# A history of LSTM states filled by DMA in the states' own order, and read with a stride by the feed-forward part

## The diff under test

The copy HI leaves DVE. SP instead issues one transfer for each chunk, which puts both f16 parts into hist in the order they have (time then batch, 512 bytes for each partition, part and half of the features). The first LSTM step that overwrites an hs buffer waits for the transfer that reads it. The down matmuls of the feed-forward part read hist with a stride of 16 elements (32 bytes). hs_f is kept with time innermost, so that the two sums over time read neighbouring elements, and the LSTM step writes and reads it with a stride of 64 bytes. The store of the adapters, which lie in hist during the setup, is split in two, and the loop on SP is unrolled by two.

```diff
-        hist = sb("hist", [P, 2, KC, B, T], F16)
+        hist = sb("hist", [P, 2, KC, T // LT, LT * B], F16)
...
-        hs_f = sb("hs_f", [P, 2, LT, KC, B])
+        hs_f = sb("hs_f", [P, 2, KC, B, LT])
...
-            28: [("SM",)], 29: [("HI",)], 34: [("MX", 8), ("MX", 9), ("AC", 1)], 35: [("MX", 10), ("MX", 11)],
+            28: [("SM",)], 34: [("MX", 8), ("MX", 9), ("AC", 1)], 35: [("MX", 10), ("MX", 11)],
...
+            def history(r, par):
+
+                sp.wait_ge(s_h, LT * r + LT + 1)
+                dst = hist[:, :, :, bass.ds(r, 1), :].rearrange("p n c h t -> p (n c h) t")
+                sp.dma_start(dst, hs[:, 1 - par].rearrange("p n c t b -> p (n c) (t b)")).then_inc(s_hist, 16)
...
-            def transfers(moe, cut, late, res, b):
+            def transfers(moe, cut, late, res, b, par):
...
                 if moe:
                     expert_load(b, 1)
+                if res:
+                    history(b - 3, par)
                 if cut:
                     expert_load(b + 1, 0)
...
-            sp.dma_start(adapters.bitcast(I32), hist_flat[:, 0:EF * EB].bitcast(I32)).then_inc(s_rd, 16)
+            half = EF * EB // 4
+            for k, done in enumerate((s_rd, s_hist)):
+                sp.dma_start(adapters.bitcast(I32)[:, half * k:half * (k + 1)],
+                             hist_flat[:, 2 * half * k:2 * half * (k + 1)].bitcast(I32)).then_inc(done, 16)
...
-            with sp.Fori(3, B - 1) as b:
-                transfers(True, True, True, True, b)
-            transfers(True, False, True, True, B - 1)
+            with sp.Fori(0, (B - 4) // 2) as i:
+                transfers(True, True, True, True, 2 * i + 3, 1)
+                transfers(True, True, True, True, 2 * i + 4, 0)
+            transfers(True, False, True, True, B - 1, 1)
...
+            by_batch = hist[:].rearrange("p n c h (t b) -> p n c (h t) b", b=B)
...
-                            rhs = hist[:, hp, c, bass.ds(2 * i + n, 1), :].rearrange("p o t -> p (o t)")
+                            rhs = by_batch[:, hp, c, :, bass.ds(2 * i + n, 1)].rearrange("p t o -> p (t o)")
                             ins = mm(banks[n][0:R, 0:T], down[wp][:, c, :], rhs, start=(k == 0 and c == 0),
...
-            pe.wait_ge(s_hist, B)
+            pe.wait_ge(s_hist, 16 * (B + 1))
...
                     dve.wait_ge(s_tc, t + 1)
+                    if s == 0 and not (isinstance(c, int) and c == 0):
+                        dve.wait_ge(s_hist, 16 * c)
...
-                    V.scalar_tensor_tensor(hs_f[:, xp, s], gates[:, 2 * KC:3 * KC], 1.0, tanc[:], ALU.add, ALU.mult
+                    V.scalar_tensor_tensor(hs_f[:, xp, :, :, s], gates[:, 2 * KC:3 * KC], 1.0, tanc[:], ALU.add, ALU.mult
...
-                    V.tensor_tensor(hs[:, xp, 1, :, s, :], hs_f[:, xp, s], hs[:, xp, 0, :, s, :], ALU.subtract).then_inc(s_h, 1)
+                    V.tensor_tensor(hs[:, xp, 1, :, s, :], hs_f[:, xp, :, :, s], hs[:, xp, 0, :, s, :], ALU.subtract).then_inc(s_h, 1)
...
-                if step[0] == "HI":
-                    for n in range(2):
-                        ins = V.tensor_copy(hist[:, n, :, :, bass.ds(LT * r, LT)],
-                                            hs[:, 1 - par, n].rearrange("p c t b -> p c b t"))
-                    ins.then_inc(s_hist, 1)
-                    dve.wait_ge(s_hist, r + 1)
-                else:
+                if step[0] == "SM":
                     h_f = hs_f[:, 1 - par]
-                    by_t = h_f.rearrange("p t c b -> p (c b) t")
+                    by_t = h_f.rearrange("p c b t -> p (c b) t")
```

More of the change, by code:

```diff
@@ L54, in mixer_kernel @@
     B, T, D = 16, 256, 256
+    LT = T // B
     KC = D // P
@@ L74, in mixer_kernel @@
     EARLY_B = 4
-    LT = T // B
     mixed = nc.dram_tensor("mixed", [T, D], F32, kind="Internal").ap()
@@ L152, in mixer_kernel @@
         small = sb("small", [P, 448])
-        hist_flat = hist[:].rearrange("p n c b t -> p (n c b t)")
+        hist_flat = hist[:].rearrange("p n c h t -> p (n c h t)")
         adapt = hist_flat[:, 0:EF * EB].rearrange("p (e n) -> p e n", e=EF)
@@ L273, in mixer_kernel @@
         idx_first = sb("idx_first", [1, E], I32)
-        fold_rows = hs_f[:].rearrange("p m t c b -> p (m t c b)")
+        fold_rows = hs_f[:].rearrange("p m c b t -> p (m c b t)")
         fold_bias = fold_rows[0:EF + 1, 0:D]
@@ L406, in mixer_kernel @@
         LATE = ("PVL", "EXL", "OEL", "ON", "OA", "AH", "AT", "AE", "PJ", "XB", "PX", "XW", "XE")
-        RES = ("RS", "RE", "SM", "HI")
+        RES = ("RS", "RE", "SM")
         def active(step, on):
@@ L601, in _ @@
                 load_next(i)
-            transfers(True, False, False, False, 1)
+            transfers(True, False, False, False, 1, 1)
             for i in SUMS[1:]:
@@ L629, in _ @@
             sp.wait_ge(s_rd, 16)
-            with sp.Fori(3, B - 1) as b:
-                transfers(True, True, True, True, b)
-            transfers(True, False, True, True, B - 1)
+            sp.wait_ge(s_hist, 16)
+            with sp.Fori(0, (B - 4) // 2) as i:
+                transfers(True, True, True, True, 2 * i + 3, 1)
+                transfers(True, True, True, True, 2 * i + 4, 0)
+            transfers(True, False, True, True, B - 1, 1)
             for b in range(B, B + 3):
-                transfers(False, False, b <= B + 1, True, b)
+                transfers(False, False, b <= B + 1, True, b, b % 2)
                 if b == B:
@@ L1606, in do @@
                         moe(x, b)
-                    elif x[0] in ("SM", "HI"):
+                    elif x[0] == "SM":
                         finish(x, b, par)
```

## The computation

```python
x = x + attn(cond_moe(x, cond_1024))
h = lstm(x)                                  # [16, 256, 256]
base = einsum('btd,od->bto', h, base_W) + base_b
m1 = h.mean(axis=1)
m2 = (h * h).mean(axis=1)
idx = argmin(losses(m1, m2, disc_mu, disc_sigma), axis=0)
r = relu(einsum('btd,bdr->btr', h, down_W[idx]) + down_b[idx])
a = einsum('btr,brd->btd', r, up_W[idx]) + up_b[idx]
y = einsum('btd,bod->bto', a, conv_W[idx]) + conv_b[idx]
return x + base + y
```

## Baseline

| | |
|---|---|
| median of 3 runs | 1617.14 us (1608.62 to 1624.74) |
| the profiled execution | 1617.32 us, span 1615.5 us, mean granted PE clock 0.916 |
| PE busy | 1314.2 us (81%) |
| DVE busy | 1033.7 us (64%) |
| ACT busy | 918.0 us (57%) |
| 600 to 1000 us: PE, DVE, ACT busy | 346.39, 264.53, 249.70 us of 400 |
| granted clock 600 to 1000 us; 1550 us to the end | 0.97; 0.60 |
| chain that ended last | PE 47%, DVE 22%, issue 10%, ACT 10% |
| first and last sum over h (L1576) start | 286.0 and 1550.6 us |
| DMA share of the span, queue 1 | 24.2% |

### Profiler output for the unedited kernel

The page is one execution under the profiler, slowest core; times in us unless marked ns, Lnnn a source line. Parts: engine busy times, 40 slices in busy tenths (PEclk is TensorE's granted clock), DMA queues, the critical chain, the costliest instruction groups (busy, mean ns, idle before and its releaser), DMA issues.

```text
span 1615.5 us, 46420 instructions
## 1 busy us (share of the span) xinstructions
PE 1314.2 (81%) x17890; PEld 965.6 (60%) x17890; DVE 1033.7 (64%) x3178; ACT 918.0 (57%) x2132; POOL 9.2 (1%) x18
## 2 busy tenths in 40 slices
PE   4786988898888888897889888897989898766457
PEld 3553667666566656675666656575767666544334
DVE  6784657676666666675766657665767676654554
ACT  5664566666566656665565656666666666333211
POOL 2000000000000000000000000000000000000000
PEclk9997999999999999999999999999999999765655
DMA  7953312222212111222222121112222120010024
GB/s 248 332 222 130 105 67 68 74 67 74 69 61 73 59 36 57 80 61 75 67 70 70 61 60 69 41 55 75 67 74 67 67 67 15 14 54 15 9 81 134
DMA packets 113741, 128.71 MB, mean 80 GB/s; under 512 B 74829, under 2 KB 98008, under 8 KB 109402
## 3 DMA queue, kind: packets, MB, share of 16 engines
q1 hardware_dynamic: 112858, 125.38, 24.2%
q10 hardware_dynamic: 640, 0.10, 0.0%
HBM read 102.91 MB, written 22.57 MB: 78 GB/s over the span
## 4 chain that ended last, share of the span: by engine, by line
PE 47%; DVE 22%; issue 10%; ACT 10%; DVEq 1%; ACTq 0%; SPq 0%; DMA 0%
PE bank L727 8%; PE bank L743 7%; PE bank L939 5%; PE bank L951 5%; PE bank L956 4%; PE bank L884 4%; DVE mneg L1478 3%; PE bank L789 3%; DVE hh L1407 2%; PE bank L834 2%; DVE pre L1542 2%; DVE pre L1544 2%; ACT probs L1123 2%; DVE prod L1548 2%; PE bank L915 2%
## 5 line engine op out<-in xcount | busy, mean ns | idle before, releaser
L727 PE MATMUL bank<-xs,wsel 128*128 128x256 f16 x1536 | 206.8, 276 | 23.8 <-ACT hh L1073 23.8
L1158 ACT ACTIVATE gates<-pre 128x128 f32<-128x128 f32 x256 | 80.7, 315 | 252.8 <-DVE pre L1544 251.3
L743 PE MATMUL bank<-hh,wsel 128*128 128x256 f16 x1536 | 216.2, 287 | 5.7 <-DVE hh L1407 5.7
L951 PE MATMUL bank<-hs,lstm_w 128*128 128x16 f16 x4096 | 142.9, 170 | 69.5 <-DVE hs L1555 50.7
L951 PEld LDWEIGHTS bank<-hs,lstm_w 128*128 128x128 f16 x4096 | 132.5, 97 | 101.3 <-DVE hs L1555 67.6
L1542 DVE TENSOR_TENSOR pre<-bank,xw 128x128 f32<-128x128 f32 x256 | 74.2, 290 | 182.6 <-PE bank L956 179.5
L1478 DVE TENSOR_REDUCE mneg<-bank 128x2 f32<-128x512 f32 x256 | 168.6, 686 | 34.5 <-PE bank L849 34.3
L1123 ACT ACTIVATE probs<-bank 128x512 f32<-128x512 f32 x256 | 140.7, 594 | 85.5 <-PE bank L884 67.5
L727 PEld LDWEIGHTS bank<-xs,wsel 128*128 128x128 f16 x1536 | 136.7, 98 | 61.2 <-ACT hh L1073 29.0
L1407 DVE TENSOR_TENSOR hh<-sq,hh 128x512 f16<-128x512 f32 x192 | 131.7, 688 | 63.9 <-ACT hh L1073 63.8
L743 PEld LDWEIGHTS bank<-hh,wsel 128*128 128x128 f16 x1536 | 142.9, 102 | 49.3 <-issue 25.2
(11 more groups left out here) (215 smaller groups left out, 2050.8 us busy)
## 6 DMA issues: line engine op xcount, KB each, us to landing
wsel<-expert_blocks SPq DMA_DIRECT2D x30, 2053.0 KB, 8.7
xt<-in_xT SPq DMA_DIRECT2D x16, 256.0 KB, 2.7
xw<-in_ew SPq DMA_DIRECT2D x4, 1024.0 KB, 9.6
hist<-in_ew SPq DMA_DIRECT2D x4, 1024.0 KB, 9.8
expert_blocks<-wsel SPq DMA_DIRECT2D x8, 512.0 KB, 11.5
xr<-in_xL SPq DMA_DIRECT2D x16, 256.0 KB, 3.3
mixed<-an SPq DMA_DIRECT2D x16, 256.0 KB, 2.1
an<-mixed SPq DMA_DIRECT2D x256, 16.0 KB, 1.9
```

The lines of the kernel that those rows point to most:

```text
L727: ins = mm(bank[:, second * T:(second + 1) * T], w1[wp][:, c, ch * P:(ch + 1) * P], xs[:, xp, c, :], start=(second == 0 and k == 0 and c = ...
L743: ins = mm(y_bank[:, m * T:(m + 1) * T], w2[wp][:, ch, m * P:(m + 1) * P], hh[:, hp, ch, :], start=(ch == 0 and k == 0 and m == 0), stop=( ...
L951: mm(hb[:, g, 0:B], wl[1][1][:, cc, g * P:(g + 1) * P], last[:, 0, cc, prev, :], start=(g == 0 and cc == 0), stop=False, skip_group_check= ...
L1158: A(gates[:, 0:GC], pre[:], ACT.Tanh, scale=UN / 2).then_inc(s_sig, 1)
```

## Measured

About level: a run takes 0.31% more time than it did.

With the change the kernel takes 1622.86 us (median of 22 runs, 1615.79 to 1631.1); the kernel before, in as many runs beside it, takes 1618.08 us (1608.62 to 1624.74). The ratio is 1.0031, with a 95% interval of 1.0016 to 1.0046: slower, by about 5 us. The profiled execution has a span of 1622.5 us, against 1615.5 us before.

A forecast was written before the change was run, and what follows sets the result against it. PE, busy 346 of 400 us in steady steps, was held to lose the rest to waits in the fixed order of ACT and DVE. Sums -8, copies -2, strided read +3 made -7 us: 1610 us, with 1596 to 1624 8 times in 10.

The forecast's parts named there:

- The sign: Whole kernel: -8 -2 +3 = -7 us; faster by over 1% 0.20, within 1% 0.70, slower by over 1% 0.10.
- The strided read: Down matmuls reading hist, in series with ACT and DVE: 0.25 to 0.3 us each, 3 to 8 us over 96, counted +3.
- The strongest way to the other side: Stride doubles 96 down matmuls (+0.22 us each, 21 us), sums stay at 1.03 us; near 1636 us; no chance of its own.
- The sums: Two sums over time, ahead of the LSTM update: 0.68 us a chunk back, 11 us over 16 chunks, counted -8.
- The copies: HI copies on DVE, 18.9 us: removal worth about nothing in steady steps, 2 us in last steps and before choosing adapters.
- The transfers and their waits: Transfers into hist: small, finished long before their readers; no term in the sum.
- The other half of the rival: Sums over time: stay at 1.03 us because their 32 short rows, not the stride, make them long; no chance of its own.

## Review

### Why the prediction was wrong

The main cause of the measured outcome: the 96 down matmuls of the feed-forward part read the history with a stride of 32 bytes, so that one takes 0.46 us instead of 0.21 us, in series with ACT and DVE, and the loop over pairs of batches grew from 56.1 to 83.2 us. With the whole change kept and only this read made contiguous the kernel took 1592.14 us instead of 1622.86 us, a ratio of 0.985 to the kernel before, where the change had 1.003. All else in the change gains about 25 us, and the read gives back more.

- **The sign, faster by 7 us: wrong.** The kernel became 5 us slower (ratio 1.0031, 1.0016 to 1.0046). The time of 1622.86 us lies inside the forecast range of 1596 to 1624 us, but that is luck: the sum behind the forecast (-8 us for shorter sums, -2 us for the copies, +3 us for the strided read) was off in two terms that partly cancel, the sums by more than 10 us and the read by more than 20 us.
- **The strided read, counted as +3 us: the step that failed.** It took the rate at which DVE's copy read the same stride (1.2 ns an element) as the rate for PE. Even by that rate 256 elements take 0.31 us, 9 us more over 96 matmuls, and it counted the lower end of its 3 to 8 us. The loop got 27.2 us longer. Twelve down matmuls went from 2.76 to 5.70 us; without the last one (0.42 and 0.64 us from its start to its end) that is 0.213 and 0.460 us each, and 96 x 0.247 us = 23.7 us. The other 3.5 us go with the clock: the loop had a mean granted clock of 0.62 before and 0.50 after, and loops with the contiguous read took 53.3 us at 0.72, 56.1 us at 0.62 and 58.0 us at 0.56. With this read alone changed in the kernel before, the loop took 83.1 us and the kernel 1636.83 us (ratio 1.0106, 1.0075 to 1.0137). The strongest way to the other side had been named with nearly this size, a doubling for 21 us, but was held unlikely.
- **The evidence stood in a row that was used for something else.** The sums over strided f32 took 1028 ns against 686 ns for 512 neighbouring elements, 0.67 ns an element more. The prediction took this as the price of a stride on DVE and did not carry it to PE. DVE's copy, whose source has the stride of 32 bytes too, looked as if it paid no such price (1.2 ns an element), and of the two rows the cheaper one was chosen. But it had nothing to be compared with: DVE's casts of 512 neighbouring f32 elements to f16 took 0.42 us against 0.64 us for the copy, and no copy of f16 neighbours of that size was timed. The Trainium skill has a rule for this, in "SBUF — State Buffer", in the section "Door 1: The DMA port swizzle": SBUF works in lines of 16 bytes, full bandwidth needs at least two hits to a line, and an access that goes to a new line pays. At half clock the runs agree on the threshold: twelve matmuls over every 4th f16 element (two to a line) took 2.88 us against 2.76 us for neighbours, while over every 8th (one to a line) one took about 0.45 us. At full clock two hits were not enough: neighbours took 1.60 us for twelve, and every 4th element was no faster than at half clock. The same section of the Trainium skill also gives 8 bf16 as a stride without cost; here the 16-byte stride, 8 elements of f16, cost nearly as much as 32 bytes, and the measurement decides.
- **The sums, counted as -8 us: right in mechanism, too small.** The two sums fell by 0.68 us a chunk, and PE's wait in each steady step fell from 1.70 to 1.02 us, the whole of it; nothing else closed in. What was missed is the clock: in the steady steps PE spent 34.2 us at half clock instead of 51.1 us, worth another 8.5 us by estimate. With f32 h in the new order alone, the copies still on DVE, the kernel took 1596.52 us (ratio 0.9856, 0.9828 to 0.9885) with 30.6 us at half clock. What went is one kind of fall: in the three profiles with long sums (the kernel before among them) 15 stretches of 3.4 us are at half clock, five of which begin 1.3 to 1.7 us behind the start of the matmuls that waited 1.7 us for the exponentials at the sums; in the five profiles with short sums, where that wait is 1.02 us, none begins there and 9 or 10 such stretches' worth is left. That the shorter sums bring clock back is shown by the runs; what decides about the other falls is left open. The fall at 846 us before came behind a wait of PE of 1.44 us at another place, and after the change the same wait (1.43 us) stood there without a fall.
- **The copies, worth nothing in the steady steps and 2 us behind them: right, with 1.1 us found behind them.** With the copies replaced by transfers, the read contiguous and the sums left long, the 12 steady steps took 1056.7 us as before, the last steps and the choice 1.1 us less, and the kernel 1616.75 us (ratio 0.9982, 0.9957 to 1.0008). 18.9 us of DVE work turned into DVE's waiting for PE (0.88 to 2.00 us at that place).
- **The transfers and their waits, counted as nothing: right.** Each lands after 2.7 us in the median, and with the transfers in place and the contiguous read the 12 steady steps took 1038.6 us, against 1038.0 us with the new order of f32 h alone and the copies on DVE.
- **The other half of the rival, that 32 short rows and not the stride made the sums long: not so.** With time innermost there are still 32 rows of 16, and the sums take 679 and 686 ns.

### What to carry to other kernels

An order that is free to write is paid for by its reader: before a transposing copy is dropped, price the strided read on the engine that will do it, on the path where it runs. Here 19 us of copies off the path were traded for 27 us on it, and the profitable part of the change was one that touched neither, the f32 layout for the sums. Keep f16 elements that PE reads one after another at least two to 16 bytes (at full clock even two cost time), and look for the work that stands ahead of a wait of PE, not for the engine's total: 0.68 us taken from such a place came back about twice, the second time as clock.

### What the runs showed of the hardware

- PE's reading of a strided f16 operand fits a pace of one fresh group of 16 bytes in about 1.8 ns (strides of 8, 16 and 32 bytes were run): 256 elements with one to a group take 0.45 to 0.46 us (strides of 16 and 32 bytes), with two to a group 0.225 us ((2.88 - 0.405) / 11, where 0.405 is the last one from its start to its end), so 1.76 ns a group. At two to a group the pace was the same at 1.2 GHz and in a pair that began at 2.4 GHz, so PE's clock did not set it; contiguous elements took 0.213 us at 1.2 GHz and about 0.12 us ((1.60 - 0.27) / 11) at 2.4 GHz. With one to a group only the half clock was seen.
- DVE pays for a stride with f32 as well: 0.67 ns an element more when the sums read with a stride of 128 bytes, and (207 - 185) / 32 = 0.69 ns when the LSTM step writes h_f with a stride of 64 bytes; reading it so cost (206 - 193) / 32 = 0.4 ns. Its f16 copy with a source stride of 32 bytes took 636 ns for 512 elements; what part of that is the stride was not tried.
- A PE that spends its time in strided matmuls is shown as busy, 68.0 of 83.2 us in the loop at a granted clock of 0.50, where before it was 40.1 of 56.1 us at 0.62. Busy alone does not tell whether matmuls compute or read.
